# Block maxima in units of four heads, Newton steps on GpSimd, and a reordered setup and tail

### What is the reference?

```python
def _L0_conv_ref(x, Wq, Wk, Wv, Wo, rel_pos_bias, particle_rel_pos_bias):   # H = 8 heads of hd = 16
    xf = x.reshape(B, L, C)                     # L = N * T = 768 tokens, C = 128
    q, k, v = (xf @ W).reshape(B, L, H, hd).transpose(0, 2, 1, 3)   # for W in Wq, Wk, Wv
    att = jnp.einsum('bhqd,bhkd->bhqk', q, k) * (1.0 / math.sqrt(hd))
    att = att.reshape(B, H, N, T, N, T) + bias_t + bias_p           # relative biases of T and N
    att = jnp.where(causal[None, None, None, :, None, :], att, -jnp.inf)   # causal in T alone
    att = jax.nn.softmax(att.reshape(B, H, L, L), axis=-1)
    return ((att @ v).transpose(0, 2, 1, 3).reshape(B, L, C) @ Wo)

def _L1_attn_ref(inputs, Wq, Wk, Wv, W1, b1, w2, b2):               # additive attention, 16 hidden
    A = jnp.einsum('bse,he->bsh', q, W1[:, :e]) + b1
    B = jnp.einsum('bse,he->bsh', k, W1[:, e:])
    hidden = jnp.tanh(A[:, :, None, :] + B[:, None, :, :])
    attn = jax.nn.softmax(jnp.einsum('bijh,h->bij', hidden, w2) + b2[0], axis=-1)
    return jnp.einsum('bij,bjd->bid', attn, v)

def _L1_ffn_ref(x, gate_w, w1, b1, w2, b2):     # E = 8 experts, top 2, F = 512, capacity 1.25 N/E
    probs = jax.nn.softmax(xf @ gate_w.T, axis=-1)
    topk_vals, topk_idx = jax.lax.top_k(probs, K)
    ...
    h = jax.nn.gelu(jnp.einsum('ecd,edf->ecf', expert_in, w1) + b1[:, None, :], approximate=False)
    expert_out = jnp.einsum('ecf,efd->ecd', h, w2) + b2[:, None, :]
    ...

x = x + _L0_conv_ref(_gn(x), ...)
t = _to_tokens(x)
t = t + _L1_attn_ref(_ln_t(t), ...)
t = t + _L1_ffn_ref(_ln_t(t), ...)
```

### Which lines change?

A unit of the maxima becomes four heads by one block of 128 keys (the first block of queries: two units of two heads), so 44 units for 56 in a batch; the maxima over the blocks of keys are taken by six small reductions for each four heads. GpSimd makes the three Newton steps for the scale of x1. Of the drains between its sums one stays, with another in the ticks that scatter. GpSimd, not DVE, makes the bias tables of the setup; loads of the setup change their order. In the last passes the exponentials of the logits come after the tanh, extra matmuls are issued whose result nobody reads, and ACT calls a Gelu once early.

```diff
@@ -85,16 +85,14 @@
-MAX_PARTS = [(0, 0, P, 2), (1, 0, 2 * P, 2), (2, 0, 3 * P, 1), (3, 0, 4 * P, 1), (4, 0, 320, 1), (4, 320, 320, 1),
-             (5, 0, HALF, 1), (5, HALF, HALF, 1)]
-MAX_UNITS = [(h, n, qb, lo, keys, part) for quad in range(2) for part, (qb, lo, keys, n) in enumerate(MAX_PARTS)
-             for h in range(4 * quad, 4 * quad + 4, n)]
-QUAD_UNITS = len(MAX_UNITS) // 2
-MAX_COUNTS = [(("pre", 22), 3), (("pre", 23), 5), (("max", 0), 4), (("max", 1), 4), (("max", 2), 3), (("max", 3), 3),
-              (("max", 4), 2), (("max", 5), 3), (("max", 6), 1),
-              (("max", 7), 1), (("max", 8), 3), (("max", 9), 3), (("max", 10), 1), (("max", 11), 3), (("max", 12), 3),
-              (("max", 13), 1), (("max", 14), 2), (("max", 15), 2), (("max", 16), 1), (("max", 17), 4), (("max", 18), 2),
-              (("max", 19), 2)]
+BLOCK_PAIRS = [(qb, kb) for qb in range(6) for kb in range(qb + 1)]
+HEADS_OF_QUAD = [(0, 2, 0, 0), (2, 2, 0, 0)] + [(0, 4, qb, kb) for qb, kb in BLOCK_PAIRS[1:]]
+MAX_UNITS = [(4 * quad + h, n, qb, kb) for quad in range(2) for h, n, qb, kb in HEADS_OF_QUAD]
+QUAD_UNITS = len(HEADS_OF_QUAD)
+MAX_COUNTS = [(("pre", 22), 3), (("pre", 23), 4), (("max", 0), 3), (("max", 1), 3), (("max", 2), 2), (("max", 3),
+              2), (("max", 4), 2), (("max", 5), 2), (("max", 6), 1), (("max", 7), 1), (("max", 8), 2), (("max",
+              9), 2), (("max", 10), 1), (("max", 11), 3), (("max", 12), 2), (("max", 13), 1), (("max", 14), 2),
+              (("max", 15), 2), (("max", 16), 1), (("max", 17), 3), (("max", 18), 1), (("max", 19), 1)]
 assert sum(n for _, n in MAX_COUNTS) == len(MAX_UNITS)
@@ -103,10 +101,12 @@
 NORM_AT = ((4, 3), (5, 0), (5, 2), (6, 0))
+SCALE_AT = 20
 SPLIT = 18
...
 RING = 3
+WARM_AT = {3: 14, 7: 4, 8: 16, 12: 90}
 PARTS = 4
@@ -616,13 +623,18 @@
+            sp.wait_ge(ring_filled, 2)
+            load_x(1)
             sp.wait_ge(made, 3)
...
             sp.dma_start(q_max[96:112, :, :], hot_n.unsqueeze(1).to_broadcast([16, H, L])).then_inc(copies_in, 16)
-            sp.wait_ge(setup_act, 1)
-            sp.dma_start(k_max[48:96, :, :], ct_wide).then_inc(copies_in, 16)
-            sp.dma_start(k_max[96:112, :, :], cn_wide).then_inc(copies_in, 16)
             sp.sem_inc(x2_stored, 16)
+
+            def copy_tables():
+                sp.wait_ge(setup_act, 1)
+                sp.sem_inc(sp_passed, 1)
+                sp.dma_start(k_max[48:96, :, :], ct_wide).then_inc(copies_in, 16)
+                sp.dma_start(k_max[96:112, :, :], cn_wide).then_inc(copies_in, 16)
@@ -693,6 +705,7 @@
                             if not positive(c):
+                                copy_tables()
                                 load_max(c, 0)
@@ -787,6 +800,27 @@
                 pool.dma_start(cleared[0], clear_source).then_inc(rows_sent, 16)
+                g.tensor_copy(tn_hi, tn_raw)
+                pool.drain()
+                g.tensor_tensor(tn_rest, tn_raw, tn_hi, ALU.subtract)
+                pool.drain()
+                g.tensor_copy(tn_mid, tn_rest)
+                pool.drain()
+                g.tensor_tensor(tn_lo, tn_rest, tn_mid, ALU.subtract)
+                pool.drain()
+                for r in range(3):
+                    g.tensor_scalar(tn_parts[:, r, :], tn_parts[:, r, :], part_mask[:, r:r + 1], None, ALU.mult)
+                pool.drain()
+                g.tensor_tensor(tn_mid, tn_mid, tn_lo, ALU.add)
+                pool.drain()
+                g.tensor_tensor(tn_all, tn_hi, tn_mid, ALU.add)
+                pool.drain()
+                g.memset(flag[:, 0:1], 0.0).then_inc(bias_made, 1)
+                for h in range(H):
+                    last = g.tensor_copy(bias_q[0:64, h, :].rearrange("p (b n t) -> p b n t", n=16, t=8),
+                                         tn_all[0:64, :].rearrange("p (w h) -> p w h", h=H)[:, :, h][:, ::-1]
+                                         .rearrange("p (b t) -> p b t", t=8).unsqueeze(2).to_broadcast([64, TB, 16, 8]))
+                last.then_inc(bias_made, 1)
@@ -798,12 +832,30 @@
                 for o in range(3):
-                    if ps.has("max") and (o or TICKS - SEND_FROM < q <= SEND_FROM):
+                    if o == 2 or TICKS - SEND_FROM < q <= SEND_FROM:
                         pool.drain()
...
+            def norm_scale(ps):
+
+                var, y, tmp = (ln_small[:, 0, r, 0:TB] for r in range(3))
+                pool.wait_ge(x1_seeded, ps.batch("mid") + 1)
+                pool.sem_inc(pool_passed, 1)
+                for step in range(3):
+                    g.tensor_tensor(tmp, y, y, ALU.mult)
+                    pool.drain()
+                    g.tensor_tensor(tmp, tmp, var, ALU.mult)
+                    pool.drain()
+                    g.tensor_scalar(tmp, tmp, -0.5, 1.5, ALU.mult, ALU.add)
+                    pool.drain()
+                    last = g.tensor_tensor(y, y, tmp, ALU.mult)
+                    if step == 2:
+                        last.then_inc(x1_scaled, 1)
+                    else:
+                        pool.drain()
+
             def sends(ps):
@@ -818,6 +870,8 @@
                         sums(ps, t)
+                    if t == SCALE_AT and ps.has("mid"):
+                        norm_scale(ps)
                     if ps.has("end"):
@@ -894,12 +948,14 @@
                         exp_logits(ps.batch("end"), 5)
-                    if ps.has("add") and t >= 5 and t % 4 == 1:
+                    if ps.has("add") and ps.has("mid") and t >= 5 and t % 4 == 1:
                         exp_logits(ps.batch("add"), t // 4 - 1)
...
                         s.activation(hidden[:, t % SLOTS, 0:3, :], hidden[:, t % SLOTS, 0:3, :], ACT.Tanh)
+                        if not ps.has("mid") and t >= 5 and t % 4 == 1:
+                            exp_logits(b, t // 4 - 1)
                         if not positive(b) and t in CLEAR_AT:
@@ -908,6 +964,8 @@
                         s.activation(rt[:, 1, :, :], rt[:, 0, :, :], ACT.Exp).then_inc(gate_exp, 1)
+                        if not ps.has("add"):
+                            s.activation(logit_bias[:, 0:1], ident[:, 0:1], ACT.Gelu)
@@ -978,6 +1037,10 @@
                 last.then_inc(logits_added, 1)
+
+            def keep_warm(n):
+                for _ in range(n):
+                    mm(scores[:, 0, :], ones_bf[0:112, :], bias_q[:, 0, 0:512], start=True, stop=True)
@@ -1047,10 +1110,10 @@
                 elif name == "max":
-                    h, n_, qb, lo, keys, part = MAX_UNITS[i]
+                    h, n_, qb, kb = MAX_UNITS[i]
                     for j in range(n_):
-                        last = mm(bank[:, keys * j:keys * j + keys], q_max[:, h + j, P * qb:P * qb + P],
-                                  k_max[:, h + j, lo:lo + keys], start=True, stop=True)
+                        last = mm(bank[:, P * j:P * j + P], q_max[:, h + j, P * qb:P * qb + P],
+                                  k_max[:, h + j, P * kb:P * kb + P], start=True, stop=True)
                 elif name == "maxT":
@@ -1111,6 +1174,11 @@
                             add_logits(ps.batch(stage), q)
+                        if slot == 2 and ps.has("add") and not ps.has("mid"):
+                            keep_warm(3)
+                        if slot == 3 and not ps.has("add") and ps.has("end") and not positive(NB - ps.b):
+                            if t in WARM_AT:
+                                keep_warm(WARM_AT[t])
                         if slot == 2 and ps.has(values_stage):
@@ -1138,27 +1206,6 @@
             def prepare():
-                dve.wait_ge(made, 2)
-                v.tensor_copy(tn_hi, tn_raw)
-                dve.drain()
-                v.tensor_tensor(tn_rest, tn_raw, tn_hi, ALU.subtract)
-                dve.drain()
-                v.tensor_copy(tn_mid, tn_rest)
-                dve.drain()
-                v.tensor_tensor(tn_lo, tn_rest, tn_mid, ALU.subtract)
-                dve.drain()
-                v.tensor_scalar(tn_all, tn_hi, part_mask[:, 0:1], None, ALU.mult)
-                dve.drain()
-                v.scalar_tensor_tensor(tn_all, tn_mid, part_mask[:, 1:2], tn_all, ALU.mult, ALU.add)
-                dve.drain()
-                v.scalar_tensor_tensor(tn_all, tn_lo, part_mask[:, 2:3], tn_all, ALU.mult, ALU.add)
-                signal()
-                for h in range(H):
-                    v.tensor_copy(bias_q[0:64, h, :].rearrange("p (b n t) -> p b n t", n=16, t=8),
-                                  tn_all[0:64, :].rearrange("p (w h) -> p w h", h=H)[:, :, h][:, ::-1]
-                                  .rearrange("p (b t) -> p b t", t=8).unsqueeze(2).to_broadcast([64, TB, 16, 8]))
-                signal()
-
                 dve.wait_ge(weights_in, 16 * 24)
@@ -1257,16 +1306,16 @@
                 elif name == "max":
-                    h, n_, qb, lo, keys, part = MAX_UNITS[i]
-                    v.tensor_reduce(max_halves[:, h:h + n_, part], bank[:, 0:n_ * keys].rearrange("p (h k) -> p h k", h=n_),
```

(64 more changed lines are left out.)

### What does the profiler show before the change?

One profiled execution on the slowest core, in us unless ns is written; L12 is line 12 of the kernel. 1 busy time (PEld: TensorE's weight loads), 2 busy tenths in 40 slices (PEclk: granted clock), 3 DMA queues, 4 the chain that ended last, 5 costly groups with the idle time before them and its releaser, 6 DMA issues.

```text
span 2383.0 us, 56242 instructions
## 1 busy us (share of the span) xinstructions
PE 2053.2 (86%) x17665; PEld 1122.5 (47%) x17665; DVE 1675.7 (70%) x4534; ACT 1683.2 (71%) x1933; POOL 1461.3 (61%) x1525
## 2 busy tenths in 40 slices
PE   2889999989998999989998999999999977549986
PEld 1344444444444444444444444444444433338775
DVE  5787787787878787868786878787877665324433
ACT  5238787877887788778787878788878977613332
POOL 3006576656666656565666666666657877627777
PEclk7799999999999999999999999999999988869998
DMA  4546322322222223222323131313131000025553
GB/s 94 89 86 128 95 48 61 55 62 56 61 56 61 56 59 57 58 60 51 66 50 68 42 70 29 81 32 77 32 65 32 12 6 4 7 54 90 84 86 37
DMA packets 157499, 137.99 MB, mean 58 GB/s; under 512 B 24665, under 2 KB 149814, under 8 KB 157104
## 3 DMA queue, kind: packets, MB, share of 16 engines
q1 hardware_dynamic: 119376, 109.87, 22.5%
q0 software_dynamic: 23824, 16.85, 5.2%
q10 hardware_dynamic: 13968, 7.30, 1.2%
HBM read 82.68 MB, written 54.52 MB: 58 GB/s over the span
## 4 chain that ended last, share of the span: by engine, by line
PE 39%; DVE 22%; issue 13%; DVEq 9%; POOL 6%; ACT 4%; POOLq 3%; DMA 2%; SPq 0%; another core or an unknown queue 0%; ACTq 0%
PE logits L978 12%; DVE max_halves L1261 4%; POOL out_dram L583 4%; PE ring L1052 3%; PE av_bank L964 3%; POOLq L802 3%; PE ring L1074 3%; PE ring L1066 3%; PE scores L948 3%; PE scores L951 2%; ACT hidden L902 2%; DVE logit_bias L1447 2%; POOL hidden L803 2%; PE ring L1071 2%; DVEq L1448 2%
## 5 line engine op out<-in xcount | busy, mean ns | idle before, releaser
L803 POOL TENSOR_SCALAR hidden<-b_rep,a_cols 128x768 f32<-128x768 f32 x1152 | 1057.1, 920 | 765.6 <-issue 302.9
L902 ACT ACTIVATE hidden<-hidden 128x2304 f32<-128x2304 f32 x384 | 816.1, 2125 | 16.4 <-POOL hidden L803 16.4
L978 PE MATMUL logits<-hidden,w_shifted 128*32 128x384 f32 x6144 | 591.6, 504 | 65.3 <-ACT hidden L906 30.9
L879 ACT ACTIVATE probs<-scores 128x512 f32<-128x512 f32 (+1 forms) x768 | 391.9, 545 | 325.6 <-PE scores L951 320.9
L1261 DVE TENSOR_REDUCE max_halves<-ring 128x1 f32<-128x384 f32 (+4 forms) x896 | 471.3, 550 | 115.8 <-PE ring L1052 114.2
L906 ACT ACTIVATE hidden<-b_rep,a_cols 128x768 f32<-128x768 f32 x384 | 358.4, 933 | 0.0
L1052 PE MATMUL ring<-k_max,q_max 112*128 112x384 bf16 (+4 forms) x1024 | 296.0, 319 | 34.8 <-DVE max_halves L1261 25.9
L978 PEld LDWEIGHTS logits<-hidden,w_shifted 128*32 128x32 f32 x6144 | 164.0, 110 | 314.9 <-issue 246.7
L948 PE MATMUL scores<-bias_q,onehot_k 112*128 112x512 bf16 (+1 forms) x768 | 276.4, 360 | 4.8 <-ACT probs L879 1.8
L951 PE MATMUL scores<-q_parts,k_parts 98*128 98x256 bf16 (+1 forms) x1536 | 277.3, 262 | 0.0
L814 POOL DMA_INDIRECT expert_rows<-rows,slots x198 | 199.5, 1007 | 64.2 <-issue 32.7
(11 more groups left out here) (262 smaller groups left out, 2585.8 us busy)
## 6 DMA issues: line engine op xcount, KB each, us to landing
qk_parts<-qk_parts_sb SPq DMA_DIRECT2D x16, 1152.0 KB, 4.7
q_parts<-qk_parts SPq DMA_DIRECT2D x192, 96.0 KB, 3.2
k_parts<-qk_parts SPq DMA_DIRECT2D x192, 96.0 KB, 4.3
q_max<-qk_parts SPq DMA_DIRECT2D x96, 96.0 KB
k_max<-qk_parts SPq DMA_DIRECT2D x96, 96.0 KB
expert_rows<-clear_row ACTq DMA_DIRECT2D x9, 792.0 KB, 5.0
x_in<-in_x_dram SPq DMA_DIRECT2D x96, 64.0 KB
x<-in_x_dram SPq DMA_DIRECT2D x96, 64.0 KB
```

The source lines that it names most:

```text
L803: last = g.tensor_scalar(hidden[:, q % SLOTS, o, :], b_rep[:, side], 1.0, a_cols[:, side, a_col(q, o):a_col(q, o) + 1], ALU.mult, ALU.add)
L879: s.activation(probs0[:, d % 3, 2 * pair:2 * pair + 2, 0:n_], scores[:, pair].rearrange("p (j l) -> p j l", j=2)[:, :, 0:n_], ACT.Exp) \
L902: s.activation(hidden[:, t % SLOTS, 0:3, :], hidden[:, t % SLOTS, 0:3, :], ACT.Tanh)
L978: last = mm(logits[32 * g:32 * g + 32, half, 0:HALF], w2_shifted[:, k, :], hidden[:, q % SLOTS, g, HALF * half:HALF * half + HALF], start= ...
```

### What were the times without the change?

| what | before |
|---|---|
| median of three runs | 2385.2 us (2379.06 to 2388.39) |
| profiled execution | 2384.78 us, span 2383.0 us |
| busy share of the span | PE 86%, DVE 70%, ACT 71%, POOL 61% |
| chain that ended last | PE 39%, DVE 22%, issue 13%, DVEq 9%, POOL 6%, ACT 4% |
| longest piece of the chain at the setup's bias copies | 34.29 us: DVE bias_q L1157, 4.39 us |
| granted clock of PE, mean | 0.951 |

### Faster or slower?

The kernel now needs 2.6% less time.

The kernel after the change takes 2321.24 us (median of 4, 2314.89 to 2323.07), the one before 2382.13 us in the same comparison: 0.9736 of the time, 95% interval 0.9706 to 0.9767, some 61 us less. The profiled execution's span is 2321.2 us against 2383.0.

A forecast was written before the change was run, and what follows sets the result against it. No engine was taken as full; PE and DVE handing a ring of three banks to and fro set the end. Passes 21, setup 10 and tail 14 sum to 45 us less: 2340 us, range 2308 to 2372.

The forecast's parts named there:

- VectorE loses a little under 3 us of work a pass, and half of it is on the path: In 14 passes, fewer reductions and Newton steps leaving DVE save under 3 us each; half counts, 1.5 us, 21 us total.
- Fewer drains on GpSimd shorten a tick that is not the limit: In the repeated pass, fewer drains on POOL shorten a tick that does not set the end; no gain was counted.
- The strongest way to slower: POOL without drains holds DVE back or gives x1's scale late: 2 us in 16 passes, about 2400 us; slower 0.04.
- Short matmuls cost PE nothing, and twelve handovers go: On PE, matmuls of the maxima rise from 64 to 168 a batch, costing under 1 us; twelve handovers go.
- The setup gives about 10 us: In the setup, table copies leave DVE, 4.4 us of them on the chain; with earlier loads about 10 us.
- The tail gives about 14 us by clock, order and table: In the tail, matmuls keeping the clock up, tanh ahead of exp and early table load give about 14 us.

### Why the prediction came out as it did

The forecast was 2340 us in a range of 2308 to 2372, faster; the kernel took 2321.2 us. The time fell in the range, but the reasons held only in part, and that the sum came near is partly luck: two of its three terms are close to what their stretches gave, for other reasons than those forecast.

**The main cause.** Of the 61.8 us that the profiled execution is shorter, 24.6 lie in the full passes and 18.9 in the setup. In a full pass of 24 ticks TensorE can't begin the transposes of the normed x1 until VectorE has scaled it in six short float32 operations, and the time of ticks 20 to 22 follows the end of the last of the six: 5.11 us after the start of ScalarE's tanh of tick 20 before, 3.35 us after. In all eleven kernels measured, the later it ends, the longer those ticks are, from 16.85 us (3.30 us) to 22.75 us (7.45 us). The six operations take as long after as before, 2.45 us for 2.41; they come earlier. Two things bring them forward. With the larger units of the maxima the last reduction lies ahead of both groups of three and no longer between them, so the second follows 1.10 us sooner. And the three Newton steps, nine operations, are no longer ahead of them on VectorE, while one drain fewer between GpSimd's sums makes the scale come from GpSimd in time. GpSimd also reaches its next sums only behind the steps, so the first three scalings run unheld.

The Newton steps and the drain, each alone, are worth nothing or less: the steps alone gave 2386.2 us, the drains alone 2401.4 us, against some 2380. Taken out of the whole change (2321.2 us) they cost most: with the steps back on VectorE it took 2376.6 us, with both drains back 2359.8 us. The loss with the steps back lies in ticks 20 to 22 (22.0 us against 17.1, 59 us in twelve passes, of which other ticks give 5 back): the first scaling begins 1.06 us later, and the six take 4.46 us for 2.45. With both drains back VectorE waits 1.5 us a pass for the scale. The steps and the drain as a pair, on the kernel before, weren't run, so what the two give without the other parts is not shown.

**"VectorE loses a little under 3 us of work a pass, and half of it is on the path": 21 us in the full passes and their neighbours.** They gave 30 us (24.6 in the twelve, 5.7 at their entry), and VectorE lost 4.3 us a pass (1153.84 to 1102.20 us over twelve). The size is near, the rule behind it was wrong. Work taken from VectorE by the larger units alone, 1.5 us a pass, moved the kernel by 0.23%, inside its interval; the steps alone took 2.5 us a pass from it and the full passes were 5 us longer. It isn't the work as such that counts but when the last scaling of x1 ends.

**"Fewer drains on GpSimd shorten a tick that is not the limit."** This step failed. Alone they made the kernel 0.67% slower (1502 us in the full passes for 1467), and back in the whole change both drains cost 39 us. GpSimd, busy 62% of the time, helps to set ticks 20 to 22, by what it holds up and by when it delivers the scale.

**The strongest way to slower** had both halves of the mechanism, VectorE held back by GpSimd without its drains, or the scale coming late. Each was real in a kernel with one part: 1.41 us of wait for the scale with both drains back, and with the drains alone six scalings that take 3.41 us for 2.41 a pass. What it missed is that each part cures the other's harm.

**"Short matmuls cost PE nothing, and twelve handovers go."** Right: PE was busy 296.0 us with the maxima before and 272.0 after, with 2.6 times as many matmuls.

**"The setup gives about 10 us."** This term was too small. The start of the steady work came 18.9 us earlier, 17.5 us of it with the setup alone: not only the 4.4 us of table copies left VectorE, the idle 10.6 us before the second batch went too, since its load no longer waits for the first batch's split. In the total the setup is no fixed term: alone it gave 2396.6 us, slower than before, and taken out of the whole change it cost 35 us, of which 15 are at the start.

**"The tail gives about 14 us by clock, order and table."** The stretch was 12.1 us shorter, but not for that reason. This step failed too. Without the tail's part the stretch was as short (472.4 us against 473.2) and the kernel took 2312.4 us, no slower than with it. The clock before the experts did go up, 0.90 for 0.54, in a stretch where PE had 10 us of work in 36. With the maxima, the steps, the drains or the setup alone, of which only the drains act in the last passes, the same stretch took 472 to 480 us, against 485 before. What shortens it is not known.

**What stays open.** The setup alone made the full passes 23 us longer, and taking it out of the whole change made them 13.7 us longer, with the same instructions in the loop. The loop repeats one pattern from pass to pass (with the setup alone, three scalings took 2.3 us in some passes and 0.9 in others), so a shift at its entry or in where the code lies may choose another pattern; neither was tried. This bounds what single parts show: differences of 20 us in the passes can be such a shift. The 54 us that the passes lose with the steps back are well above it and seen in the rows themselves. The 32 us with both drains back are above it, with 18 of them in the ticks named. The 13.7 us with the old units back are not, though the rows show 1.15 us a pass of them between the two groups of scalings.

### What carries over to other kernels?

Ask not only which engine is busiest but which short VectorE operations stand between two stages, what lies ahead of them on VectorE, and what GpSimd is doing at that moment: three scalings that take 0.86 us free took 1.77 us beside two sums in a row and 3.12 us beside an indirect DMA issue and two sums, and TensorE, kept waiting 3.70 us there, ran at half clock for the next 8 us. Try parts that touch the same wait together as well as alone: here moving work to GpSimd (0.26% slower, inside its interval) and taking a break out of its stream (0.67% slower) belong to a change that is 2.6% faster. And before adding matmuls to hold the clock up, look how much work TensorE has in that stretch.

### What did the runs show that was not expected?

- Operations of 128x6 elements are held up like large ones: 0.77 and 0.64 us beside sums for 0.17 us otherwise.
- The six scalings of x1 take as long in the faster kernel as in the slower one (2.45 and 2.41 us a pass); only their place in the pass differs.
- 10.6 us of idle time in the setup were only a load that waited, and went with one reordering; the same reordering alone made the kernel 0.57% slower.
- With the steps back on VectorE the transposes of x1 wait 46.6 us in all for its scaling, against 15.2 us in the whole change and 21.2 us before, and the kernel loses 55 us: the wait is followed by slower matmuls (granted clock 0.50 over 8 us, then), and over the twelve full passes the mean clock is 0.96 instead of 0.99.
